# Group norm, attention and a depthwise convolution on eight cores: start of the kernel, replication of the denominators and placement of side work changed

**Profile.** The page is one execution under the profiler, slowest core; times in us unless marked ns, Lnnn a source line. Parts: engine busy times, 40 slices in busy tenths (PEclk is TensorE's granted clock), DMA queues, the critical chain, the costliest instruction groups (busy, mean ns, idle before and its releaser), DMA issues.

```text
span 578.4 us, 8876 instructions; the slowest of 8 cores (572.3 to 578.4 us)
## 1 busy us (share of the span) xinstructions
PE 537.4 (93%) x3062; PEld 346.4 (60%) x3062; DVE 380.1 (66%) x646; ACT 332.2 (57%) x638; POOL 373.5 (65%) x298
## 2 busy tenths in 40 slices
PE   0789998999799999999999999999898999998997
PEld 0678555644456545657656555444345777677997
DVE  3679885675557766646568577667564768774664
ACT  1511554678556665645745655666576888605772
POOL 4510393859958776388879679876699653716560
PEclk9989998999899999999999999999998999998999
DMA  8172381044740475005573044541304014300011
GB/s 235 49 166 53 109 186 36 1 21 101 157 20 1 24 179 57 2 1 63 141 100 65 1 20 97 78 67 5 16 1 20 2 39 20 144 2 37 25 46 43
DMA packets 20581, 35.12 MB, mean 61 GB/s; under 512 B 7672, under 2 KB 9272, under 8 KB 20536
## 3 DMA queue, kind: packets, MB, share of 16 engines
q1 hardware_dynamic: 18216, 30.61, 30.8%
q10 hardware_dynamic: 2320, 3.93, 2.5%
HBM read 9.35 MB, written 3.15 MB: 22 GB/s over the span
## 4 chain that ended last, share of the span: by engine, by line
PE 57%; issue 11%; POOL 10%; DVE 8%; DMA 6%; SPq 6%; ACT 2%; POOLq 0%; ACTq 0%; DVEq 0%
PE score_t L995 11%; PE side L970 10%; PE acc_o L1010 10%; PE side L958 6%; PE side L1073 6%; SPq L900 5%; POOL probsum L774 5%; DVE halfmax L1478 5%; PE acc_d L1024 4%; PE side L941 2%; POOL y_first L774 2%; PE side L1052 2%; DMA y_first<-in_x 2%; PE acc_d L1073 2%; PE side L1108 2%
## 5 line engine op out<-in xcount | busy, mean ns | idle before, releaser
L1478 DVE TENSOR_REDUCE halfmax<-side 128x1 f32<-128x512 f32 x370 | 236.5, 683 | 112.9 <-PE side L970 112.5
L1226 ACT ACTIVATE probs<-score_t 128x512 f32<-128x512 f32 x384 | 215.8, 597 | 130.4 <-PE score_t L995 117.0
L774 POOL TENSOR_TENSOR probsum<-probs 128x1024 f32<-128x1024 f32 x46 | 108.7, 2384 | 96.4 <-ACT probs L1226 58.6
L995 PE MATMUL score_t<-qp,kp 97*128 97x512 f32 x384 | 160.0, 426 | 5.5 <-ACT probs L1226 5.0
L970 PE MATMUL side<-kp,qp 96*128 96x512 f32 x370 | 149.6, 431 | 7.3 <-DVE halfmax L1478 5.1
L970 PEld LDWEIGHTS side<-kp,qp 96*128 96x128 f32 x370 | 70.7, 192 | 61.3 <-DVE halfmax L1478 27.3
L995 PEld LDWEIGHTS score_t<-qp,kp 97*128 97x128 f32 x384 | 73.4, 192 | 44.5 <-ACT probs L1226 28.2
L774 POOL TENSOR_TENSOR probsum<-probsum,probs 128x1024 f32<-128x1024 f32 x40 | 94.3, 2382 | 0.0
L1010 PE MATMUL acc_o<-probs,v 128*32 128x512 f32 x768 | 93.3, 603 | 0.2 <-ACT probs L1226 0.2
L1010 PEld LDWEIGHTS acc_o<-probs,v 128*32 128x32 f32 x768 | 20.0, 109 | 45.2 <-issue 34.6
L1073 PE MATMUL side<-tent_hi,stage 128*128 128x252 f32 (+5 forms) x144 | 41.8, 291 | 0.1
(11 more groups left out here) (172 smaller groups left out, 784.0 us busy)
## 6 DMA issues: line engine op xcount, KB each, us to landing
qp<-stage SPq DMA_DIRECT2D x72, 128.0 KB, 2.4
kp<-zw SPq DMA_DIRECT2D x60, 128.0 KB, 2.4
y_first<-in_x SPq DMA_DIRECT2D x6, 512.0 KB, 6.3
rden<-kp SPq DMA_DIRECT2D x44, 64.0 KB, 6.8
attn<-in_x SPq DMA_DIRECT2D x4, 512.0 KB, 4.6
kp<-zw ACTq DMA_DIRECT2D x12, 128.0 KB, 4.4
out_y<-y_first SPq DMA_DIRECT2D x3, 512.0 KB, 2.6
v<-in_x SPq DMA_DIRECT2D x3, 512.0 KB, 4.8
```

What stands on the lines that cost most here:

```text
L774: e.tensor_tensor(total, before, probs[:, u % PROB_RING, heads, :], ALU.add).then_inc(done, 1)
L995: pe.matmul(score_t[k % 2][:], kp[0:3 * D + 1, s, j, t * P:(t + 1) * P], qp[0:3 * D + 1, s, qc, j, :], start=True, stop=True).then_inc(st_ ...
L1226: act.activation(probs[:, u % PROB_RING, j, :], score_t[k % 2][:], ACT.Exp, scale=SCALE).then_inc(exp_done, 1)
L1478: dve.tensor_reduce(halfmax[:, half, col, keys:keys + 1], side[BANK["smax", a, k]][:], AX.X, ALU.max).then_inc(smax_read, 1)
```

**Old kernel.**

- time, median of 3 runs: 582.75 us (581.35 to 583.51)
- the profiled execution, its own time: 580.27 us
- span of its slowest core (core 2): 578.4 us
- spans of all cores: 572.3 to 578.4 us
- mean granted TensorE clock of the cores: 0.978 to 0.989
- busy: TensorE, its weight loads: 537.4 us (93%), 346.4 us (60%)
- busy: VectorE (DVE), ScalarE (ACT), GpSimd (POOL): 380.1, 332.2, 373.5 us
- TensorE busy in 0 to 18 us: 1.25 us
- TensorE busy in 18 to 58 us: 37.2 of 40 us
- TensorE busy in 58 to 248 us: 182.5 of 190 us
- TensorE busy in 248 to 415 us: 164.8 of 167 us
- TensorE busy in 415 to 578.4 us: 151.6 of 163.4 us

**Reference program.**

```python
# x: (16, 384, 32, 32), float32
def gn(v, G=32, eps=1e-5):            # mean and variance over groups of 12 channels x 1024 pixels
    return (v - mean) / sqrt(var + eps)
def attention(x):                     # 1024 tokens, 12 heads of 32
    q, k, v = x_tokens @ qkv_w.T
    a = softmax(q @ k.T * 32 ** -0.5)
    return (a @ v) @ proj_w.T + proj_b
x = x + attention(gn(x))
x = x + depthwise_conv_11x11(gn(x), kernels_from_4_points)
```

**Change tried.**

- The loads of the start go through SyncE's queue alone, x in halves first, then the weights in five parts instead of four.
- For the first image the mean is taken off first (four parts on ScalarE, two on DVE) while rstd is made; the high part is one scaled cast, the low part one fused DVE operation. `shift` is gone. Epsilon is added where the deviations are summed.
- TensorE gets 14, 5 and 9 products ("warm") whose result is not used, ahead of and between the products of the group norm.
- The inverted denominators go to a small DRAM tensor (before: spare rows of `kp` in SBUF) and come back replicated by one DMA instead of four.
- In the first pass ScalarE issues packing DMAs for j = 0 only; SyncE issues the rest.
- The last maxima rows have a place of their own in the weaving, and the constants of the placement are other ones.

```diff
-W_PARTS = ((0, P), (C, C + P), (P, C), (C + P, 3 * C))
-W_FIRST = 2
+W_PARTS = ((0, P), (C, C + P), (2 * C, 3 * C), (P, C), (C + P, 2 * C))
+W_FIRST, W_VALUES = 2, 3
...
-    order = stats_x(0) + [("gn", 0, 0, 0)] + [("split_weights", i) for i in range(W_FIRST)] + group_norm(0, 0)[1:]
-    for at in range(XN_PARTS + XN_LAG):
-        if at < XN_PARTS:
-            order += [("norm_x", 0, at), ("xn_hi", 0, at)]
-        if at >= XN_LAG:
-            order += [("xn_rest", 0, at - XN_LAG)]
+    order = [("warm", WARM[0])] + stats_x(0) + [("gn", 0, 0, 0)] + [("split_weights", i) for i in range(W_FIRST)]
+    order += [("warm", WARM[1]), ("gn", 0, 0, 1), ("rstd", 0, 0), ("warm", WARM[2])]
+    for name in ("centre", "xn_hi", "xn_rest"):
+        order += [(name, 0, at) for at in range(XN_PARTS)]
...
-            place(max(QK_STEPS[a][1] + 0.5, STEPS * (a - 1) + 1) + PACK_APART * j, ("pack", a, j))
+            place(max(QK_STEPS[a][1] + 0.5, STEPS * (a - 1) + 1 + PACK_FROM) + PACK_APART * j, ("pack", a, j))
...
-            maxima_left = n <= HALVES * MAX_UNITS
+            maxima_left = n < HALVES * MAX_UNITS or n == HALVES * MAX_UNITS and k >= (LAST - KT) * HG - ROWS_AHEAD
...
-READ_LAG = .15
-MAX_RATE = HG * (1 + 1 / 40)
-READY = .05
-SIDE_EARLY = .15
-OUT_LAG = .25
-Y_FIRST = 46.5
-RECIP_STEPS = (3.5, 5)
-PACK_APART = 1
-GN_AFTER = (0, .7, 1.4, 2, 3.3, 4)
-INVERT_STEPS = 1.5
-MAX_CATCH = 8
-MAX_EARLY = 5.5
-PACK_EARLY = 2
-QK_STEPS = {1: (.6, 3.2), 2: (5.5, 12.5), 3: (22, 32), 4: (38, 43.2), 5: (54.5, 59.5)}
-X_STATS = (0.5, 7)
-X_NORM = (12.8, 21)
-V_SECOND = (43.3, 50.5)
-PROJ_STEPS = ((50.5, 54.5), (60.5, 64.5))
-CONV_FROM = LAST - STEPS + 4
+READ_LAG = 0.2
+ROWS_AHEAD = 13
+PACK_FROM = 1.0
+MAX_RATE = 4.12
+READY = 0.08
+SIDE_EARLY = 0.05
+OUT_LAG = 0.2
+Y_FIRST = 46.0
+RECIP_STEPS = (4.0, 5)
+PACK_APART = 0.85
+GN_AFTER = (0.6, 1.5, 2.4, 3.0, 4.7, 5.4)
+INVERT_STEPS = 1.75
+MAX_CATCH = 5
+MAX_EARLY = 6.4
+PACK_EARLY = 1.4
+WARM = (14, 5, 9)
+QK_STEPS = {1: (0.8, 3.2), 2: (5.7, 12.5), 3: (23, 31.8), 4: (37.3, 43.0), 5: (55.2, 60.5)}
+X_STATS = (0.3, 6.2)
+X_NORM = (12.6, 22)
+V_SECOND = (42.8, 50.2)
+PROJ_STEPS = ((51.5, 54.5), (60.5, 64.5))
+CONV_FROM = 84
...
-        den_rows = kp[3 * D + 1:3 * D + 1 + HG, 0, 0, 0:QN].bitcast(F32)
+        den_rows = nc.dram_tensor("den_rows", (HG, QN), F32, kind="Internal").ap()
...
             for ct in range(CT):
-                sp.dma_start(y_first[:, ct], x_b[0][:, ct]).then_inc(x_loaded[ct], 16)
-            sp.dma_start(gavg_s[:], gavg).then_inc(gavg_loaded, 16)
+                for part, landed in ((slice(0, QN), x_first), (slice(QN, TOK), x_loaded)):
+                    sp.dma_start(y_first[:, ct, part], x_b[0][:, ct, part]).then_inc(landed[ct], 16)
+                if ct == 0:
+                    sp.dma_start(gavg_s[:], gavg).then_inc(gavg_loaded, 16)
+            for i, (lo, hi) in enumerate(W_PARTS):
+                sp.dma_start(w_raw[:, :, lo:hi], wqkv[:, :, lo:hi]).then_inc(w_loaded[i], 16)
+            sp.dma_start(wproj_raw, wproj).then_inc(wproj_loaded, 16)
...
-                sp.dma_start(den_rows, den_flat[:]).then_inc(den_gathered, 16)
+                sp.dma_start(den_rows.rearrange("j (p n) -> (j p) n", n=HG * QN // P), den_flat[:]).then_inc(den_gathered, 16)
                 sp.wait_ge(den_gathered, 16 * (x + 1))
-                for j in range(HG):
-                    sp.dma_start(rden[D * j:D * j + D, :], den_rows[j:j + 1].unsqueeze(1).to_broadcast([1, D, QN])).then_inc(den_back, 16)
+                sp.dma_start(rden[:], den_rows.unsqueeze(1).to_broadcast([HG, D, QN])).then_inc(den_back, 16)
...
+            def warm(n):
+
+                pe.wait_ge(x_first[0], 16)
+                for _ in range(n):
+                    pe.matmul(acc_d[:, 0:P], y_first[:, 0, 0:P], y_first[:, 0, 0:P], start=True, stop=True)
...
-            for i, (lo, hi) in enumerate(W_PARTS):
-                act.dma_start(w_raw[:, :, lo:hi], wqkv[:, :, lo:hi]).then_inc(w_loaded[i], 16)
-            act.dma_start(wproj_raw, wproj).then_inc(wproj_loaded, 16)
...
+                if b == 0:
+                    act.wait_ge(rstd_ready[0], 1)
+                    n = at - CENTRED_ON_ACT
+                    act.wait_ge(centred[n >= 0], (n if n >= 0 else at) + 1)
+                    act.activation(xn_hi[:, ct, half], full_xn(b, ct)[:, half], ACT.Copy,
+                                   scale=rstd[0][:, 0:1]).then_inc(xn_hi_ready, 1)
+                    return
...
-                if a > 0:
+                if a > 0 or j > 0:
                     return
                 act.wait_ge(lo_ready, 4)
...
-            def norm_x(b, at):
+            def centre(b, at):
...
-                dve.tensor_scalar(full_xn(b, ct)[:, half], raw_x(b, ct)[:, half], rstd[0][:, 0:1], shift[0][:, 0:1],
-                                  ALU.mult, ALU.add).then_inc(xn_full, 1)
+                dve.wait_ge(gn_step[0], MEAN_READ)
+                dve.tensor_scalar(full_xn(b, ct)[:, half], raw_x(b, ct)[:, half], gmean[0][:, 0:1], None,
+                                  ALU.add).then_inc(centred[1], 1)
...
-                dve.tensor_tensor(xn_lo[:, ct, half], full_xn(b, ct)[:, half], xn_hi[:, ct, half].bitcast(F32),
-                                  ALU.subtract).then_inc(xn_lo_ready, 1)
+                dve.scalar_tensor_tensor(out=xn_lo[:, ct, half], in0=full_xn(b, ct)[:, half], scalar=rstd[0][:, 0:1],
+                                         in1=xn_hi[:, ct, half].bitcast(F32), op0=ALU.mult,
+                                         op1=ALU.subtract).then_inc(xn_lo_ready, 1)
```

More of the change, by code:

```diff
@@ L45 @@
 XN_PARTS = CT * QC
-XN_LAG = 3
+CENTRED_ON_ACT = 4
 CHUNKS = CT * IMG // CHUNK_ROWS
@@ L112, in sum_free @@
     return same[-1] + 1 if same else 0
-GN_LINKS = [6, 6]
+GN_LINKS = [5, 6]
 MEAN_READ = 2
@@ L450 @@
 READ_BY = {"qk_hi": "qk", "v_out": "v", "proj_out": "proj", "turn_hi": "turn"}
-READ_LAG = .15
+READ_LAG = 0.2
+ROWS_AHEAD = 13
+PACK_FROM = 1.0
 MAX_BANKS = 3
 MAX_SLACK = 3
-MAX_RATE = HG * (1 + 1 / 40)
-READY = .05
-SIDE_LATE = .6
-SIDE_EARLY = .15
-OUT_LAG = .25
-Y_FIRST = 46.5
-RECIP_STEPS = (3.5, 5)
-PACK_APART = 1
-GN_AFTER = (0, .7, 1.4, 2, 3.3, 4)
-INVERT_STEPS = 1.5
+MAX_RATE = 4.12
+READY = 0.08
+SIDE_LATE = 0.6
+SIDE_EARLY = 0.05
[5 more added lines that the diff above has]
+INVERT_STEPS = 1.75
 MAX_AHEAD = MAX_UNITS+6
-MAX_CATCH = 8
-MAX_FASTER = .25
+MAX_CATCH = 5
+MAX_FASTER = 0.25
 EARLY_BANKS = (0, 1, 3, 6, 7)
-MAX_EARLY = 5.5
-PACK_EARLY = 2
+MAX_EARLY = 6.4
+PACK_EARLY = 1.4
+WARM = (14, 5, 9)
 QK_AHEAD = 3
-QK_STEPS = {1: (.6, 3.2), 2: (5.5, 12.5), 3: (22, 32), 4: (38, 43.2), 5: (54.5, 59.5)}
-X_STATS = (0.5, 7)
-X_NORM = (12.8, 21)
-V_SECOND = (43.3, 50.5)
-PROJ_STEPS = ((50.5, 54.5), (60.5, 64.5))
-CONV_FROM = LAST - STEPS + 4
+QK_STEPS = {1: (0.8, 3.2), 2: (5.7, 12.5), 3: (23, 31.8), 4: (37.3, 43.0), 5: (55.2, 60.5)}
[4 more added lines that the diff above has]
+CONV_FROM = 84
 CONV_BESIDE = 20
@@ L694, in build @@
         tent_step = sem("tent_step")
+        x_first = [sem(f"x_first{ct}") for ct in range(CT)]
         x_loaded = [sem(f"x_loaded{ct}") for ct in range(CT)]
@@ L698, in build @@
         stats_taken = sem("stats_taken")
+        centred = [sem("centred_act"), sem("centred_dve")]
         xn_full = sem("xn_full")
@@ L766, in add_up @@
                 if SUM_HOMES[DEN_IN[u]] == 1 and 1 not in SUM_HOMES[:DEN_IN[u]]:
-                    e.wait_ge(xn_full, XN_PARTS)
                     e.wait_ge(xn_lo_ready, XN_PARTS)
@@ L791, in attn_half, with wait_weights @@
             return attn[:, g, qc * QN:(qc + 1) * QN].rearrange("p (h n) -> p h n", h=2)
-        def wait_weights(e, first):
-            e.wait_ge(w_hi_ready, W_FIRST if first else len(W_PARTS))
+        def wait_weights(e, parts):
+            e.wait_ge(w_hi_ready, parts)
             e.wait_ge(w_lo_first, W_FIRST)
-            if not first:
-                e.wait_ge(w_lo_rest, len(W_PARTS) - W_FIRST)
+            if parts > W_FIRST:
+                e.wait_ge(w_lo_rest, parts - W_FIRST)
         def wait_weigh(e, b, c):
@@ L897, in pack @@
                     sp.wait_ge(st_full, STEPS * HG * (a - 1))
-                for place in PLACES if a > 0 else PLACES[0::2]:
+                for place in PLACES if a > 0 or j > 0 else PLACES[0::2]:
                     dst, src = packing(a, j, place)
@@ L934, in _ @@
         def _(pe):
+            def warm(n):
+                pe.wait_ge(x_first[0], 16)
+                for _ in range(n):
+                    pe.matmul(acc_d[:, 0:P], y_first[:, 0, 0:P], y_first[:, 0, 0:P], start=True, stop=True)
             def values(b, t, ct):
                 if t == 0 and ct == 0:
-                    wait_weights(pe, False)
+                    wait_weights(pe, W_VALUES)
                 ps = bank_of(pe, ("v", b, t)) if ct == 0 else side[BANK["v", b, t]]
@@ L949, in qk @@
                 if i == 0 and ct == 0:
-                    wait_weights(pe, g == 0)
```

(56 more changed lines are left out.)

**Forecast.** The prediction took TensorE, busy 93% of the span, to set the end, though it waits at the start. Savings of 4.0, 0.3, 0.9 and 2.8 make 8.0; 582.75 - 8.0 + 0.5 = 575.2, said as 575 us, between 570.0 and 580.0.

**Outcome.** Change in run time: -3.8%.

| | before | after |
|---|---|---|
| time, median of 5 runs | 582.75 us (581.35 to 587.28) | 568.04 us (558.06 to 570.37) |
| ratio after / before | | 0.9618, 95% interval 0.9542 to 0.9695 |
| the profiled execution | 580.27 us | 563.64 us |
| spans of the cores | 572.3 to 578.4 us | 550.6 to 561.7 us |
| granted TensorE clock, mean of the eight cores | 0.983 | 0.993 |

The ratio leaves out executions in which one die ran at a lower clock, which three of after's five runs did; that is why it says more than the two medians do: 0.9618 x 582.75 is 560.5 us, 22 us under before.

The account below looks back on a forecast made before the run.

Parts of the forecast that it names:

- The replicated denominators: Reading back the denominators: one read in place of four, divisions earlier, but TensorE hardly waits for them: 0.
- The placement: New placement of side work: 0 with 3 us either way, as idle TensorE time after the start is 23 us, spread thin.
- The start: Kernel start up to the end of the first projection: 8.0 us saved in sum.
- x ahead of the weights: Loads at the start: x gets the DMA engines first, its statistics end at about 8.3 instead of 12.3 us: 4.0 saved.
- epsilon dropped and the mean taken off first: Between statistics and first projection product: no epsilon step, 0.3 us saved; one scaled cast left after rstd, 0.9 saved.
- warm-up: First projection: TensorE is kept running before it, so about 14 products run 0.2 us faster: 2.8 us saved.
- more packs on SyncE: Packing DMAs: queueing more of them on SyncE may cost 0.5 us.
- Everything behind should move with it: After the first projection: all later work hangs on its packed tiles and should move with its end, 8.0 us earlier.
- The other side: Middle stages: moved side work leaves tile readers colliding with the maxima, TensorE idles 10 us more, time near 585; no own chance.

**Why the prediction missed.**

The forecast was 575 us (570 to 580), 8 us off the 583 of before, all of it from the start of the kernel. The kernel came out at 0.9618 of before (0.9542 to 0.9695), 22 us faster. The direction held and the sum did not: two terms priced at nothing carried most of the gain, and the one term that was priced gave 3.4 us at the end of the first projection in place of 8.0, and 2.2 us of the time when it stood alone.

**The main cause.** The way the replicated denominators are fetched, and the new placement of the side work, each pay more than the new start, and together they take away most of the waits beside which TensorE's clock fell. (Below, half clock is a granted clock at the lower of its two levels, 1.2 GHz instead of 2.4.) Alone, against before: the DRAM replication 7.2 us (ratio 0.9876), the placement 6.5 (0.9889), the start 2.2 (0.9962); that is 15.9, and all three together gave 22.

**The replicated denominators, priced at 0 because TensorE hardly waits for the divisions: the step that failed worst.** It looked at who waits for the denominators and not at what is queued behind them. The row of score maxima that TensorE's next scores need follows the four reads on the same queue. With the old replication put back into the finished kernel, the ratio went from 0.9618 to 0.9750: the row landed when the reads were through, TensorE waited for it for 2.9 us at 155 us on core 2 (2.6 to 3.4 on all eight), and then ran 6.8 us at half clock (3.4 to 6.8 on seven). The cause is where the rows lie, not the number of reads: four reads from the DRAM tensor gave 0.9621, and no core waited. From the spare SBUF rows each read landed after 6.7 us (median), from DRAM after 2.4. The slow figure was in the profile before; it was taken for a latency that nobody waits for, and it was also a held queue, in which the row of maxima took 2.36 us to issue and 6.0 to land.

The Trainium skill, page DMA: Bandwidth & Descriptors, section Rules for kernel authors, says that an outermost dimension of fewer than 16 confines a DMA to at most that many engines. By that rule the single read, whose outermost dimension is 4, goes at a quarter of the engines. The trace agrees: its DMA share was 0.2 to 0.3 while it ran.

**The placement, priced at 0 with 3 us either way.** Alone it gave 6.5 us. Between the 160th and the 320th of the 384 score products, where no core lost its clock for long, it took 5.4 us off 186.8. In that stretch TensorE's weight loads waited 24.9 us (median core) for PSUM banks still being read before, and 17.9 with the new placement. Six constants that set the pace of the weaving gave 0.3 us of the 5.4 when changed alone, though these waits fell to 21.2. So the times of the side work, by elimination, or their joint effect with the six, have to make the gain; which of them was not tried. The forecast argued that TensorE's idle time after the start was only 23 us and spread thin; its table gives 24.3, and 11.8 of it behind 415 us. But a product is counted busy while it is held up between two others, so the busy share hid this: between those two score products TensorE was busy for 183.2 us with 964 products before, and for 178.5 with 958 with the placement alone. Six products more or less are 1.4 us at their pace of 0.23, an estimate; the rest is busy time that nearly the same products no longer took.

**The start, priced at 8.0 us.** By the end of the first projection it gave 3.4 (29.4 to 25.9, median core).
- x ahead of the weights, forecast to end the statistics at 8.3 in place of 12.3: they ended at 11.1. This term, 4.0, was the most mis-sized; it measured 1.3. The forecast used the time of the issues, but the transfers take longer. By the time the last statistics started, 10.4 us on core 6, the DMA engines of a core had moved 2.0 to 2.2 MB, and x of one image is 1.57 MB: 0.4 to 0.6 MB of other loads, issued behind most of x or all of it, went through ahead of its last bytes.
- epsilon dropped and the mean taken off first, forecast 1.2 together: without the warm-up products 0.9, from the statistics' end to the first product 4.65 us in place of 5.55. With them it took 4.5 to 7.2.
- warm-up, forecast 2.8 by the pace: the 36 products took 8.4 us in place of 11.5 before, and of 10.7 with the new start without warm-up, so 2.2 to 3.0. That size was right, but its price was left out of the sum. It was paid on the six cores on which the granted clock fell to half at 11.0 to 12.7 us, after TensorE had run the first warm-up products and then stood for 1.8 to 2.7 us: there the rest of the warm-up held the first product for 1.1 us (half clock for 3.4 us) or 2.5 (6.8 us). On the two cores on which it did not fall the warm-up held nothing up. Net, against a kernel without it, it gave 1.0 us at the projection's end.
- more packs on SyncE, forecast to cost 0.5: from the end of the first projection to the first score product it took 33.0 us with the new start alone in place of 32.7, and 31.8 with everything changed, so at most a small cost.
- "Everything behind should move with it": the first scores did, by 4.4. With the new start alone, 4.0 us there had shrunk to 1.2 at the last product: near 87 us TensorE waited up to 2.7 us for DVE, which stood behind a packing DMA (before 1.6 at most), and half clock followed.

**The clock, in no term of the sum beyond the start.** Cores of before spent 17.5 us at half clock between 20 and 545 us, cores of after 2.6. At half speed that is at most 7.5 of the 22 us. In the eight cores of ten kernels there are 188 such stretches in that part of the time, and 168 of them began within 2 us of the moment at which TensorE went on after a wait of 0.6 us or more. The longer the wait, the likelier: 53 of 65 waits of 2 us and more had one beside them, 55 of 214 of 1 to 2 us, and 64 of 523 shorter ones. By these lengths a wait of 2 us with 3.4 to 6.8 us of half clock behind it costs up to 3.7 to 5.4 us, an estimate. The link is read from where the stretches stand. The one run meant to test it, with the last maxima rows moved alone, shortened the wait only from 2.3 to 1.6 us and left the time as it was, 1.0017, so it is not proven by taking one wait away.

The Trainium skill, page TensorE: Matmul & The Clock Gate, section HAM oscillation, tells of a kernel in which TensorE waits about 3 to 5 us for a DMA and then starts its next products at half clock, every time. With the old replication put back, the stretch beside the late maxima row, granted clock 0.52 from 155 to 162 us, is such a case, with a wait of 2.9 us.

**The other side,** that moved side work would collide with the maxima, happened in part: the placement alone made TensorE wait for the maxima row at 160 us for 3.4 to 4.6 us, where before two cores waited 1.7. With the DRAM replication the wait was gone.

**Open:**
- Why the parts gave more together than alone. It is not the replication: it gave 7.2 us alone and 7.7 on top of the others. The start and the placement, with the old replication, gave 14.6 us together (0.9750) and 8.7 as a sum of both alone. Half clock was 20.9 us with the start alone, 16.2 with the placement alone and 11.9 with both, against 17.5 before; that is in line with part of it and was not tested.
- Why a wait of 0.8 to 2.2 us near 152 us went with the replication alone. The DMA that gathers the denominators was issued 6.5 us after they were ready before and 4.9 then, so SyncE's queue ran ahead; why it did is not shown.
- Which of the new side-work times pays.

**What to carry to other kernels.**

Ask of a slow DMA not only who waits for its data but what stands behind it on the queue; where rows are replicated, try them from DRAM rather than from a few SBUF rows. Price a load by its bytes and by what is issued right behind it, not by its issue times. Look at the granted clock of a warm-up too: here it fell around a pause inside it, and the rest of the warm-up became the thing to wait for. Where TensorE is busy 95% and more, look at how often its weight loads wait for a bank and at each wait beside which the granted clock falls; a wait of 2 us there can cost about twice its length.

**What the runs showed of the hardware.**

- 2 KB packets that replicate a row took 1.07 us in the median when they were read from four spare SBUF rows, and 0.08 us from DRAM; the whole 256 KB took 7.5 us against 2.7, with more engines taken.
- With the old replication a DMA of 8 KB queued behind the reads was itself slow to issue: 2.36 us on SyncE's queue, against 0.53 in after.
- Half-clock stretches lasted 3.4 to 13.7 us, and 168 of 188 began within 2 us of TensorE's going on after a wait of 0.6 us or more; 53 of 65 waits of at least 2 us had one beside them.
- With a warm-up, then a pause of 1.8 to 2.7 us, the granted clock fell to half on six of eight cores within 11 to 13 us; without the warm-up on none. On one core where it fell for 6.8 us, the last 18 warm-up instructions took 3.83 us, and 2.25 on one where it stayed up.
